# A depthwise convolution: sums evicted as two halves over three channels, and every fifth first pass on ScalarE

**Profiler page.** The page is one execution under the profiler, slowest core; times in us unless marked ns, Lnnn a source line. Parts: engine busy times, 40 slices in busy tenths (PEclk is TensorE's granted clock), DMA queues, the critical chain, the costliest instruction groups (busy, mean ns, idle before and its releaser), DMA issues.

```text
span 800.1 us, 9165 instructions
## 1 busy us (share of the span) xinstructions
PE 603.5 (75%) x3584; PEld 338.8 (42%) x3584; DVE 778.9 (97%) x548; ACT 676.3 (85%) x641; POOL 0.2 (0%) x4
## 2 busy tenths in 40 slices
PE   3875777777777777777777777777777777777776
PEld 1443444444444444444444444444444444444433
DVE  8899999999999999999999999999999999999992
ACT  3885988888888888888888888888888888888876
POOL 0000000000000000000000000000000000000000
PEclk9998999999999999999999999999999999999999
DMA  9898999999999999999999999999999999999956
GB/s 371 345 380 354 353 398 413 408 423 425 421 422 421 425 421 421 419 422 421 422 421 423 420 419 422 414 418 419 421 413 417 416 419 419 416 417 402 407 211 250
DMA packets 37158, 320.97 MB, mean 401 GB/s; under 512 B 4204, under 2 KB 4348, under 8 KB 4348
## 3 DMA queue, kind: packets, MB, share of 16 engines
q1 hardware_dynamic: 36948, 320.34, 97.5%
q10 hardware_dynamic: 168, 0.06, 0.0%
HBM read 160.34 MB, written 160.04 MB: 400 GB/s over the span
## 4 chain that ended last, share of the span: by engine, by line
DVE 86%; issue 9%; PE 2%; ACT 1%; DMA 1%; ACTq 0%
DVE xb L218 41%; DVE xb L203 22%; DVE hi L211 21%; PE sums L271 2%; DVE lo L225 1%; PE band_ps L254 1%; ACT bands L146 1%; DMA ones<-ones_rows 1%; DVE wd L195 0%; ACT lo L130 0%; ACT ob L139 0%; ACTq L152 0%; DVE wg L181 0%; DVE wa L187 0%; DVE wg L182 0%
## 5 line engine op out<-in xcount | busy, mean ns | idle before, releaser
L271 PE MATMUL sums<-hi,bands 128*128 128x407 f16 x1536 | 392.7, 337 | 176.2 <-DVE hi L211 172.2
L139 ACT ACTIVATE ob<-sums 128x814 f32<-128x814 f32 x384 | 325.4, 851 | 100.6 <-PE sums L271 100.6
L271 PE MATMUL sums<-lo,bands 128*128 128x407 f16 x1536 | 392.8, 337 | 0.0
L218 DVE SCALAR_TENSOR_TENSOR xb<-hi,xb 128x2444 f32<-128x2444 f16 x128 | 344.9, 2695 | 0.0
L130 ACT ACTIVATE lo<-xb 128x2444 f16<-128x2444 f32 x128 | 287.1, 2243 | 5.1 <-DVE xb L218 5.1
L271 PEld LDWEIGHTS sums<-hi,bands 128*128 128x128 f16 x1536 | 141.8, 97 | 301.2 <-DVE hi L211 197.3
L271 PEld LDWEIGHTS sums<-lo,bands 128*128 128x128 f16 x1536 | 150.1, 98 | 118.2 <-issue 1.9
L203 DVE TENSOR_SCALAR xb<-xb 128x2444 f32<-128x2444 f32 x128 | 182.3, 1424 | 0.2 <-DMA xb<-x_rows 0.2
L211 DVE TENSOR_SCALAR hi<-xb 128x2444 f16<-128x2444 f32 x128 | 182.3, 1424 | 0.0
L146 ACT ACTIVATE bands<-band_ps 128x768 f16<-128x768 f32 x128 | 103.3, 807 | 11.3 <-PE band_ps L254 11.3
L225 DVE TENSOR_SCALAR lo<-lo 128x2444 f16<-128x2444 f16 x128 | 101.0, 789 | 6.6 <-ACT lo L130 6.6
(11 more groups left out here) (7 smaller groups left out, 1.9 us busy)
## 6 DMA issues: line engine op xcount, KB each, us to landing
xb<-x_rows SPq DMA_DIRECT2D x128, 1222.0 KB, 14.8
out_rows<-ob SPq DMA_DIRECT2D x128, 1221.0 KB, 12.3
w<-w_rows SPq DMA_DIRECT2D x1, 108.0 KB
ones<-ones_rows ACTq DMA_DIRECT2D x1, 54.0 KB
spread<-spread_rows ACTq DMA_DIRECT2D x1, 2.2 KB
```

The costliest lines, as they stand in the source:

```text
L139: nc.scalar.activation(ob[:, t % OB, c * OUT_BLOCKS:(c + 1) * OUT_BLOCKS].rearrange("p (h n) -> p h n", h=2), sums[:, (t * CH + c) % PS, : ...
L218: nc.vector.scalar_tensor_tensor(x, hi[:, t % HB, :], -TO_HALF_GRID, x, ALU.add, ALU.subtract).then_inc(rest_ready, 1)
L271: last = nc.tensor.matmul(sums[:, channel % PS, n, 0:HALF], band, parts[k][:, first:first + HALF], start=(side == 0 and k == 0), stop=(sid ...
```

**Timings so far.**

| | before |
|---|---|
| median of 3 runs | 801.82 us (801.78 to 801.92) |
| the profiled execution | 801.87 us, its span 800.1 us |
| TensorE's granted clock, mean | 0.995 |
| VectorE (DVE) busy | 778.9 us, 97% of the span |
| ScalarE (ACT) busy | 676.3 us, 85% |
| TensorE (PE) busy | 603.5 us, 75% |
| HBM read and written | 160.34 MB and 160.04 MB, 400 GB/s over the span |
| one load, one store | 1222.0 KB and 1221.0 KB; median to landing 14.8 and 12.3 us |

**Task.**

```python
def round_to_fixed(x):
    delta = jnp.float32(2.0 ** (-FRAC_BITS))          # FRAC_BITS = 16
    bound = jnp.float32(2.0 ** (INT_BITS - 1))        # INT_BITS = 16
    q = jnp.clip(jnp.floor(x / delta) * delta, -bound, bound - 1)
    return x + jax.lax.stop_gradient(q - x)
...
xq = round_to_fixed(x)
wq = round_power_of_2(weight)     # sign * 2^clip(round(log2|w|), -14, 0)
C = x.shape[1]
out = jax.lax.conv_general_dilated(xq, wq, window_strides=(1, 1), padding=((1, 1), (1, 1)),
                                   feature_group_count=C, dimension_numbers=('NCHW', 'OIHW', 'NCHW'))
```

**Modification.** The sums of a tile lie in PSUM as two halves; each half holds 407 columns of all three channels, and one ScalarE instruction evicts it. Before, one instruction evicted all 814 columns of one channel, and three channels went round. The eviction of a tile's second half comes one step later in ScalarE's order, after the low half of the tile two ahead. The first pass of tiles 4, 9, 14, ... (25 of 128) is made by ScalarE, two tiles ahead, in place of VectorE. The matmuls are the same in number and shape, in another order.

```diff
-PS = 3
 MOVE = 1
-LAG = 1
+EVERY, AT = 5, 4
...
-        sums = ctx.enter_context(nc.psum_tensor("sums", [P, PS, 2, 512], fp32))
+        sums = ctx.enter_context(nc.psum_tensor("sums", [P, 2, CH, 512], fp32))
...
+        def act_shifts(t):
+            return t % EVERY == AT
...
-                sp.wait_ge(evicted, (t + 1) * CH)
+                sp.wait_ge(evicted, (t + 1) * 2)
...
+            def shift(t):
+
+                x = xb[:, t % XB, :]
+                act.wait_ge(x_in[t % XB], (t // XB + 1) * 16)
+                nc.scalar.activation(x, x, ACT.Copy, scale=UNIT, bias=-QUARTER).then_inc(act_shifted, 1)
...
-            def evict(t):
-                if t >= OB:
+            def evict(t, h):
+                if h == 0 and t >= OB:
 
                     act.wait_ge(stored[t % OB], t // OB * 16)
-                for c in range(CH):
-                    act.wait_ge(sums_ready, t * CH + c + 1)
-                    nc.scalar.activation(
-                        ob[:, t % OB, c * OUT_BLOCKS:(c + 1) * OUT_BLOCKS].rearrange("p (h n) -> p h n", h=2),
-                        sums[:, (t * CH + c) % PS, :, 0:HALF], ACT.Copy).then_inc(evicted, 1)
+                act.wait_ge(sums_ready, t * 2 + h + 1)
+                nc.scalar.activation(
+                    ob[:, t % OB, :].rearrange("p (c n) -> p c n", c=CH)[:, :, h * HALF:(h + 1) * HALF],
+                    sums[:, h, :, 0:HALF], ACT.Copy).then_inc(evicted, 1)
...
                 low_part(t)
-                if t >= LAG:
-                    evict(t - LAG)
-                if t // STEP + 1 < GROUPS:
-                    evict_bands(t // STEP + 1, t % STEP)
-            for t in range(TILES - LAG, TILES):
-                evict(t)
+                if t + 2 < TILES and act_shifts(t + 2):
+                    shift(t + 2)
+                if t > 1:
+                    evict(t - 2, 1)
+                if t > 0:
+                    if t - 1 + STEP < TILES:
+                        evict_bands((t - 1) // STEP + 1, (t - 1) % STEP)
+                    evict(t - 1, 0)
+            evict(TILES - 2, 1)
+            evict(TILES - 1, 0)
+            evict(TILES - 1, 1)
...
-                if t + 1 < TILES:
+                if t + 1 < TILES and not act_shifts(t + 1):
                     shift(t + 1)
...
-            def convolve(t, c):
-
-                channel = t * CH + c
-                if channel >= PS:
-
-                    pe.wait_ge(evicted, channel + 1 - PS)
+            def convolve(t, h):
+
+                if t > 0:
+
+                    pe.wait_ge(evicted, (t - 1) * 2 + h + 1)
```

More of the change, by code:

```diff
@@ L85, in conv_kernel @@
         x_shifted = sem("x_shifted")
+        act_shifted = sem("act_shifted")
         hi_ready = sem("hi_ready")
@@ L95, in conv_kernel, with on_act_upto @@
         block = ctx.enter_context(nc.Block())
+        def act_shifts(t):
+            return t % EVERY == AT
+        def on_act_upto(t):
+            return len(range(AT, t + 1, EVERY))
         @block.sync
@@ L127, in low_part @@
                 if t >= LB:
-                    act.wait_ge(sums_ready, (t + 1 - LB) * CH)
+                    act.wait_ge(sums_ready, (t + 1 - LB) * 2)
                 nc.scalar.activation(lo[:, t % LB, :], xb[:, t % XB, :], ACT.Copy,
                                      scale=-BELOW_ONE, bias=-TO_HALF_GRID).then_inc(lo_made, 1)
-            def evict(t):
-                if t >= OB:
+            def evict(t, h):
+                if h == 0 and t >= OB:
                     act.wait_ge(stored[t % OB], t // OB * 16)
-                for c in range(CH):
-                    act.wait_ge(sums_ready, t * CH + c + 1)
-                    nc.scalar.activation(
-                        ob[:, t % OB, c * OUT_BLOCKS:(c + 1) * OUT_BLOCKS].rearrange("p (h n) -> p h n", h=2),
-                        sums[:, (t * CH + c) % PS, :, 0:HALF], ACT.Copy).then_inc(evicted, 1)
+                act.wait_ge(sums_ready, t * 2 + h + 1)
+                nc.scalar.activation(
+                    ob[:, t % OB, :].rearrange("p (c n) -> p c n", c=CH)[:, :, h * HALF:(h + 1) * HALF],
+                    sums[:, h, :, 0:HALF], ACT.Copy).then_inc(evicted, 1)
             def evict_bands(group, i):
@@ L205, in high_part @@
             def high_part(t):
-                dve.wait_ge(x_shifted, t + 1)
+                if act_shifts(t):
+                    dve.wait_ge(act_shifted, on_act_upto(t))
+                else:
+                    dve.wait_ge(x_shifted, t + 1 - on_act_upto(t))
                 if t >= HB:
-                    dve.wait_ge(sums_ready, (t + 1 - HB) * CH)
+                    dve.wait_ge(sums_ready, (t + 1 - HB) * 2)
                 nc.vector.tensor_scalar(hi[:, t % HB, :], xb[:, t % XB, :], -HI_LIMIT, HI_LIMIT, ALU.max,
@@ L257, in build_bands @@
                 last.then_inc(band_sums, 1)
-            def convolve(t, c):
-                channel = t * CH + c
-                if channel >= PS:
-                    pe.wait_ge(evicted, channel + 1 - PS)
+            def convolve(t, h):
+                if t > 0:
+                    pe.wait_ge(evicted, (t - 1) * 2 + h + 1)
                 parts = hi[:, t % HB, :], lo[:, t % LB, :]
[L266 to L272, removed]
+                for c in range(CH):
+                    for side in range(2):
+                        band = bands[:, t // STEP % 2, t % STEP * CH + c, side * P:(side + 1) * P]
+                        first = c * OUT_BLOCKS + h * HALF + 1 - side
+                        for k in range(2):
+                            last = nc.tensor.matmul(sums[:, h, c, 0:HALF], band, parts[k][:, first:first + HALF],
                                                     start=(side == 0 and k == 0), stop=(side == 1 and k == 1))
@@ L291, in _ @@
                 pe.wait_ge(lo_ready, t + 1)
-                for c in range(CH):
-                    convolve(t, c)
+                for h in range(2):
+                    convolve(t, h)
 def kernel(x, L0_conv_weight):
```

**After the run.** The kernel now needs 1.1% less time.

The changed kernel takes 793.35 us (791.91 to 794.51, 4 runs) against 801.81 us (801.78 to 801.92) before: a ratio of 0.9893, with a 95% interval of 0.9876 to 0.991. It is 8.5 us faster, about 1%. The profiled execution took 794.51 us and is the slowest of the four; its span is 792.7 us.

What follows compares the result with a forecast made beforehand. VectorE and the DMA engines were both taken as full, with DMA holding the middle at about 6.0 us a tile. Gains of 4 (start), 6 (backlog) and 5 us (last eight tiles) gave 787 us, between 772 and 798 us.

Steps and rivals of the forecast that it cites:

- full at the same time: Where the change acts, VectorE is busy for all of 400 to 600 us and the DMA share is 1.01 at 419 GB/s.
- The slow growth of the loads' landing times: Sign that the DMA is already at its limit: median landing grows from 14.3 to 16.5 us in 400 us.
- Engines alone: Whole kernel if only engines counted: about 768 us, VectorE at 5.73 us a tile, ScalarE at about 5.5.
- 436 GB/s: DMA rate that VectorE's relieved pace of 5.73 us a tile would ask; no stretch of the profile shows it.
- The middle: Middle tiles: queues fill until evictions wait for stores, and a tile goes back to about 6.0 us.
- Start and backlog: Gains that stay: 4 us at the start and 6 us from a backlog worked off in the end.
- The last eight tiles: End, DMA share 0.64: VectorE's time counts and the last low part no longer queues behind three evictions; 5 us gained.
- An average of 0.27 us a tile: VectorE's saving from 25 moved first passes, about 34 us with overlaps taken off, spread over the tiles.
- The way to a slower time: ScalarE's shifted pass late for VectorE's second pass, half sums hold up TensorE: 0.1 us a tile, 812 us; slower: 0.07.

**Why the prediction was right, and where it missed.**

The main cause of the 8.5 us: VectorE had no gap before and was spared 1.34 us by each moved pass. The lead, by which the changed kernel came to a tile earlier than the kernel before, grew by these steps until the DMA queue was full and evictions had to wait for stores: to 10.6 us by tile 45 and no further. With half of each store left out, the same kernel took 768.88 us and the lead grew to 32.2 us. With the new sums but no pass moved it took 802.77 us. Of the 25 x 1.34 = 33.5 us that the change takes off VectorE, 24.1 us came back as waits of VectorE for ScalarE's pass, which stood behind evictions; these waited 43.4 us for stores.

- **VectorE and the DMA engines were said to be full at the same time.** Right. VectorE was busy for all of the middle at 6.00 us a tile. Loads and stores alone, with no engine's work, took 5.905 us a tile, and about 6.02 us when the engines did the kernel's work beside them on other buffers, with nothing of one waiting for the other. The slow growth of the loads' landing times before the change (2.2 us in 400 us) had shown it; a queue with room would not have grown.
- **Engines alone were put at 768 us, with ScalarE at 5.5 us a tile under VectorE's 5.73 us.** Right: 768.88 us with half of the store traffic.
- **5.73 us a tile was said to ask 436 GB/s, which no stretch showed.** Right: the transfers alone reached 2.502 MB in 5.905 us, 424 GB/s. The Trainium skill, page "DMA: Bandwidth & Descriptors", section "Where 436 GB/s comes from", gives 435.2 GB/s as the ceiling of the DMA fabric, and this measurement lies 3% below it. The same section gives HBM a limit of about 358 GB/s for each core and says that it binds for transfers between HBM and SBUF; here one core moved 424 GB/s to and from HBM, so the measurement decides.
- **The middle was to fall back to about 6.0 us a tile with evictions waiting for stores.** Right: 6.007 us from tile 45 to 95, and the new wait is that one.
- **Start and backlog were to give 4 + 6 = 10 us.** Right in sum, 10.6 us by tile 45, and that is in part luck: no row stood behind the 4 or the 6, and the trace has no separate part for the start, only the steps of 1.34 us until the queue was full. The size of the backlog follows the output buffers: with three in place of four the lead stopped at 5.2 us and the kernel took 797.48 us.
- **The last eight tiles were to give 5 us more, as VectorE's time counts there and the last low part no longer queues behind three evictions.** This step failed: the lead was 8.3 us at tile 120 and 7.4 us between the ends of the two spans, so in place of 5 us gained 0.9 us were lost. First, only one of the last eight tiles, 124, has a moved pass; its 1.34 us were lost at once to a wait of 1.50 us, because the eviction ahead of the pass waited 1.67 us for a store. All other late tiles took VectorE's full 6.00 us. An average of 0.27 us a tile cannot be applied to eight tiles that hold one moved pass. Second, the last low part did come sooner, and VectorE's wait for it fell from 4.15 to 2.46 us. But from the last clip to the end of the span it then took 12.8 us, where it had taken 10.5 us, as the second half of the tile before still had to be made and evicted. With the halves but no moved pass, VectorE came to its wait for the last low part at the same time as before (784.7 us) and the span still ended 0.8 us later (800.9 against 800.1 us).
- **The lead was taken to hold from the middle to the last eight tiles.** It lost 2.4 us, from 10.6 to 8.3 us. Between tiles 95 and 115 a tile took 6.12 us (122.41 us / 20), which cost 2.3 us. The transfers themselves were slower there: the loads of tiles 96 to 112 landed 6.09 us apart, and 6.08 us apart both in the kernel before and in the run of the transfers beside the engines' work on other buffers, where the 16 tiles ahead of them had taken 6.00 to 6.03 us.

The forecast of 787 us was 6 us short of the 793.35 us for these two reasons; direction and cap were as argued. The way to a slower time that it named, ScalarE's pass coming late by 0.1 us a tile, for 812 us (128 such delays on 801.8 us would be 814.6 us), did happen, at 0.19 us a tile (24.1 us / 128). It cost nothing against the kernel before, since the DMA engines held the tiles up in any case: with half as many passes moved VectorE waited only 6.7 us for them, and the kernel took 793.85 us, the same.

**What to carry to other kernels.**

When two resources are full at one pace, taking work off one of them buys only as much lead as the buffers before the other can hold: here one output buffer was worth about 5.4 us of lead, once (4.1 us between the medians with four and with three), and not 0.27 us a tile. Watch a transfer's time to landing over the run: if it grows while nothing waits, the queue is already the next limit. A run of the transfers alone gives the least time that they take (5.905 us a tile), and beside the engines' work they can take a little more (6.02 us). Moving half as many passes brought the same time (793.85 us), so the smallest relief that reaches the second limit is enough; and a saving that comes once in several tiles is counted by its tiles when a short stretch is summed.

**What the runs showed of the hardware that was not expected.**

Transfers landed more slowly beside the work of engines that touched none of their buffers: 6.016 us a tile at 303 to 700 us against 5.905 us at 205 to 701 us alone, about 2%. Up to 200 us there was no such difference (5.93 us beside the work, 5.95 us alone, from 100 us on). The two runs were made on different chips, but on the chip of the transfers alone the kernel with half as many passes moved took 6.02 us a tile behind tile 85, too.

Not all DMA engines were slower: the bytes moved at the same rate, 424 GB/s at 200 to 400 us alone and 423 GB/s both beside the engines' work and in the changed kernel. One of the 16 fell behind. A load is 128 packets. When the load of tile 100 had landed, 145 packets of later loads had already ended beside the engines' work and 124 in the changed kernel, but 21 in the transfers alone; at tile 40 these were 27, 18 and 11. Of the last load of the changed kernel 120 packets had ended by 756.4 us, and the other eight (128 / 16) ended one behind another from 758.7 to 761.3 us; the load landed at 761.8 us. A transfer has landed when its last packet has, so the slowest DMA engine sets the pace, and the GB/s column cannot show it. The distance between issues, over tens of tiles, does.

What holds this one back stays open. With the engines' work the profile lists two queues that load instructions, 0.57 MB in all, where the run of the transfers alone lists one with 0.02 MB. At the rate of one DMA engine, 26.5 GB/s (424 / 16), 0.57 MB take 22 us, an estimate; if a single engine carried them, that would be more than the 7.3 us lost from 303 to 700 us (66 times 0.11 us), but the trace does not tell which engine a packet took. The Trainium skill, page "SBUF — State Buffer", section "Who interferes with whom", says that a DMA does not contend with a compute engine. One late DMA engine among 16 does not speak against that, and the runs do not decide it: a run with the instructions but without their reading and writing would tell the two apart; it was not made. The run beside the engines also had fewer transfers in the queue (three stores and five loads at most, in place of four and eight), though in both the queue was never empty in the middle.
